# A fused masked attention layer on one core: softmax sums inverted through 32x32 transpositions, the normalization moved to ScalarE, the mask writing split over three engines, and the order of the slots changed

## The chip, the cores and the metric

One core of a Trainium2 chip runs the whole program. The metric is the device time in microseconds (us) of one execution; lower is better. TensorE is PE, VectorE is DVE, ScalarE is ACT, GpSimd is POOL, and SyncE (SP) issues the DMAs.

## The reference

```python
def _layernorm(x, axis=-1, eps=1e-05):
    m = jnp.mean(x, axis=axis, keepdims=True)
    v = jnp.var(x, axis=axis, keepdims=True)
    return (x - m) / jnp.sqrt(v + eps)
...
# x is 16 x 512 x 256, adj 512 x 512 with 1 in 64 entries set; H = 8 heads of HD = 32
h = jnp.maximum(_layernorm(x), 0.0)
q = (h @ Wq + bq).reshape(b, n, H, HD)      # k and v in the same way
scores = jnp.einsum('bqhd,bkhd->bhqk', q, k) / jnp.sqrt(jnp.float32(HD))
scores = scores + (1.0 - adj)[None, None, :, :] * -1000000000.0
attn = jax.nn.softmax(scores, axis=-1)
out = jnp.einsum('bhqk,bkhd->bqhd', attn, v).reshape(b, n, d)
return x + (out @ Wo + bo)
```

All in fp32. The kernel splits fp32 operands into a high and a low part of the type fp32r where it multiplies at the faster rate.

## The kernel before, in words

The 16 batches are worked through one after the other. A batch has two groups (g = 0, 1) of four heads, and a group has four tiles of 128 rows. So there are 32 groups, and each takes four **slots**; a batch has eight (SLOTS = 8). Every engine's program is one loop over slots s, from FIRST_SLOT to LAST_SLOT, and every engine works through its queue in the order written; semaphores tie them together. In a slot these things happen, for different groups at once:

- Maxima. `quad` (PE, L374) computes the raw scores of one row tile for four heads into the four banks ps_max, MAX_AHEAD slots before that group is needed. `maximum` (DVE, L549) adds the mask and takes each row's maximum, one bank at a time. The next `quad` waits for all four of them. After a group's last tile, `split_maxima` (DVE, L561 and L563) splits the maxima, `turn_maxima` (PE) transposes them into ps_max, `take_maxima` (ACT) copies them out and SP puts them into the stacks, the operands of the units.
- Units. `unit` (PE, L428) computes one head's scores, transposed, 128 keys by 512 queries, with mask and maximum in the same accumulation, into one of the two banks ps_prob. There are four units (j = 0 to 3) in a slot, numbered q = 4s + j. Before the matmul the bank must hold the mask: ACT writes it (`seed`, L733), or, where `by_matrix(q)` says so, PE multiplies it in (L424). `exponential` (ACT, L722) then writes the probabilities to SBUF. A bank is free again when the exponential two units before is done. ACT's order in a slot is exponential 0, [take_maxima, high_h], seed 2, exponential 1, exponential 2, seed 0 of the next slot, exponential 3, seed 1 of the next slot.
- Sums and outputs. POOL adds up the probabilities of the four key tiles (L331, 12 adds per group). `attend` (PE, L396) multiplies them with v, two slots behind. In the slot of the last key tile PE also sums over keys with a matrix of ones (L404), 32 equal rows for each head; `invert` (DVE, L606) takes the reciprocal of all 128x512, and `normalize` (DVE, L617) multiplies it in. That is in slots 1 and 5 of a batch.
- Jobs. One job per slot projects something in ps_job: q or k of a half (six matmuls), v of a half (twelve), the output of a half (eight). It is cut into four parts, which stand between the units on PE. The job of a slot waits until the one before has been taken from ps_job: by `high_part` on ACT and `low_part` on DVE for q and k, by `take_v` on ACT for v, by `take_out` on DVE for the output. `JOBS` gives the order by slot, `JOB_OF` which batch it belongs to, counted from the current one.
- Layer norm of the batch two ahead. In slot 0 DVE computes the moments, POOL a reciprocal square root in six small steps (STEPS), in slots 3 and 4 DVE normalizes (L635), in slots 6 and 7 `turn_h` (PE) transposes into ps_max1, `high_h` (ACT) and `low_h` (DVE) write hT_hi and hT_lo. The `quad` of the slot after waits for them.

PE's order in a slot is quad, attend (with the sums), unit 0, turn_maxima, turn_h, job part 0, unit 1, part 1, unit 2, part 2, unit 3, part 3. DVE's order is maximum 0, maximum 1, low_part or take_out, maximum 2, invert, maximum 3, normalize, low_h, split_maxima, layer norm. PE's wait in front of a job, and DVE's for the reciprocal:

```python
if part == 0:
    before, its = job_before(s)
    if before:
        wait(pe, job_taken[before], its + 1)
...
wait(dve, sums_done, n + 1)
dve.reciprocal(inv_sum[:, :], ps_max[0][:, :]).then_inc(inv_ready, 1)
```

Of the kernel before, what the change touches and what calls it, by code (L numbers as in the profile page):

```python
# [14 lines left out]
def gnn_attention(nc, x, adj, Wq, bq, Wk, bk, Wv, bv, Wo, bo, out):  # L15
# [6 lines left out]
    P = 128  # L22
# [26 lines left out]
    with ctx:  # L49
# [20 lines left out]
        pick = sb("pick", [2 * G, G, N])  # L70
# [11 lines left out]
        rstd = sb("rstd", [P, TT])  # L82
        normed = sb("normed", [P, TT, D])
# [19 lines left out]
        inv_sum = sb("inv_sum", [P, N])  # L103
# [49 lines left out]
        seeded = sem("seeded")  # L153
        scores_done = sem("scores_done")
# [3 lines left out]
        sums_done = sem("sums_done")  # L158
        inv_ready = sem("inv_ready")
# [13 lines left out]
        def job_at(s):  # L173

            if s < FIRST_SLOT:
                return None, 0
            b, f = divmod(s, SLOTS)
            j = JOBS[f]
            b += JOB_OF[j[0]]
            return (j, b) if has(b) else (None, 0)  # L180
# [9 lines left out]
        def by_matrix(q):  # L190

            return q < 2 or q % G == G - 1

        def seeds(q):

            return sum(not by_matrix(i) for i in range(q + 1))
# [8 lines left out]
        def _(sp):  # L205
# [5 lines left out]

            load_weight("k", Wk)
            load_weight("q", Wq)
# [11 lines left out]
            for g in range(DT):  # L225
                sp.dma_start(stacks[g][MROW:KROWS, 1, :, :].bitcast(fp32), pick[:, :, :]).then_inc(pick_stacked, 16)
# [56 lines left out]
        def _(pool):  # L283
            def inverse_deviation(b):
# [14 lines left out]
                pool.tensor_tensor(rstd[:, :], rs_guess[:, :], rs_factor[:, :], ALU.mult).then_inc(rs_step, 1)  # L299

# [12 lines left out]
            for i in range(2):  # L313
                pool.wait_ge(pick_ready, i + 1)
                pool.affine_select(out=pick[:, :, :], in_=pick[:, :, :], compare_op=ALU.not_equal, fill=-1.0,
                                   base=-i, pattern=[[-2, G], [0, N]], channel_multiplier=1).then_inc(pick_ready, 1)
# [503 lines left out]
```

## Time and profile before

| what | value |
|---|---|
| median of 3 runs | 868.09 us (860.95 to 870.09) |
| the profiled execution | 866.53 us, of which 864.7 us are the span |
| busy share of the span | PE 83%, DVE 75%, ACT 69%, POOL 65% |
| mean granted clock of PE | 0.917 of 2.4 GHz |
| ACT exponentials (L722) | 512 x 592 ns |
| ACT masks (L733) | 382 x 602 ns |
| DVE maxima (L549) | 512 x 682 ns |
| DVE reciprocals (L606) | 32 x 3353 ns |
| POOL adds (L331) | 384 of 1283 to 1289 ns |

The durations are those of one execution. The starts of DVE instructions overlap a little with the ends of the ones before, so that the distance between starts, and not the duration, says how fast a row of them goes. A start and end of a matmul is partly modelled. "[1.88 <-DVE row_max L549]" behind a row is idle time of that engine before it and what ended it.

### The profile page before, as it was taken

The numbers are of one execution on the slowest core, as the hardware profiler recorded it, in microseconds if no ns is written. First come the engines' busy times: TensorE is split into PE (matmuls) and PEld (weight loads), VectorE is DVE, ScalarE is ACT, GpSimd is POOL, SyncE is SP. The second block draws the span as 40 slices with busy tenths as digits, with TensorE's granted clock in tenths as the row PEclk, the third lists the DMA queues.
The fourth block names the chain that finished last, engine by engine and source line by source line (L and its number), as shares of the span: only waits on it lengthen the run. The fifth ranks groups of instructions, "written<-read, shape, count | busy, mean of one in ns | idle before, by whom it ended". The sixth has DMA issues, their size and how long they took to land.

```text
span 864.7 us, 13581 instructions
## 1 busy us (share of the span) xinstructions
PE 715.3 (83%) x3678; PEld 381.3 (44%) x3678; DVE 646.5 (75%) x1479; ACT 598.1 (69%) x1063; POOL 560.5 (65%) x510
## 2 busy tenths in 40 slices
PE   4668879888987988898788889878888889888874
PEld 4443435444543544454444445445444354544322
DVE  6577888698878778878888777887797786777522
ACT  1247877778686676868787586867678686877670
POOL 4007876667677576757876576777667676866663
PEclk7688999899899899989999798999899998999797
DMA  5342424353342435334242534423253532424310
GB/s 158 78 95 58 109 59 131 75 149 78 87 118 50 123 77 150 77 79 131 58 129 59 147 77 99 123 61 107 64 150 77 149 77 60 106 61 106 74 52 24
DMA packets 64170, 80.85 MB, mean 93 GB/s; under 512 B 9168, under 2 KB 38992, under 8 KB 64080
## 3 DMA queue, kind: packets, MB, share of 16 engines
q1 hardware_dynamic: 64096, 79.99, 38.0%
q8 instruction: 31, 0.51, 0.2%
q14 instruction: 43, 0.35, 0.1%
HBM read 19.01 MB, written 8.39 MB: 32 GB/s over the span
## 4 chain that ended last, share of the span: by engine, by line
issue 32%; POOL 29%; PE 21%; DVE 12%; ACT 4%; DMA 1%; POOLq 0%; SPq 0%; DVEq 0%; ACTq 0%
POOL sums L331 24%; PE ps_prob L428 5%; DVE inv_sum L606 5%; PE ps_job L492 3%; PE ps_attn L396 3%; PE ps_job L477 3%; POOL y L336 2%; PE ps_max L374 2%; ACT probsT L722 2%; PE ps_job L485 2%; DVE masked_out L549 2%; DVE normed L635 2%; POOL rs_guess L289 1%; DVE parts L573 1%; PE ps_max L448 1%
## 5 line engine op out<-in xcount | busy, mean ns | idle before, releaser
L722 ACT ACTIVATE probsT<-ps_prob 128x512 f32<-128x512 f32 x512 | 303.2, 592 | 191.2 <-PE ps_prob L428 178.0
L549 DVE CUSTOM_DVE_ANT_0 masked_out<-ps_max,mask 128x512 f32<-128x512 f32 x512 | 329.6, 682 | 133.9 <-PE ps_max L374 132.7
L331 POOL TENSOR_TENSOR sums<-sums,probsT 128x512 f32<-128x512 f32 x256 | 323.4, 1289 | 76.1 <-ACT probsT L722 75.6
L331 POOL TENSOR_TENSOR sums<-probsT 128x512 f32<-128x512 f32 x128 | 160.0, 1283 | 193.0 <-ACT probsT L722 193.0
L428 PE MATMUL ps_prob<-stacks 104*128 104x512 f32 x512 | 246.0, 482 | 26.4 <-issue 13.1
L733 ACT ACTIVATE ps_prob<-maskT 128x512 f32<-128x512 f32 x382 | 230.0, 602 | 10.8
L428 PEld LDWEIGHTS ps_prob<-stacks 104*128 104x128 f32 x512 | 101.8, 200 | 173.0 <-issue 117.4
L396 PE MATMUL ps_attn<-probsT,v_sb 128*32 128x512 f32 x1024 | 146.6, 647 | 1.3 <-ACT probsT L722 1.3
L606 DVE RECIPROCAL inv_sum<-ps_max 128x512 f32<-128x512 f32 x32 | 107.3, 3353 | 23.6 <-PE ps_max L404 23.6
L374 PE MATMUL ps_max<-parts 32*128 32x512 f32 x512 | 69.5, 530 | 55.5 <-DVE row_max L549 55.1
L492 PE MATMUL ps_job<-wo_raw,attnT 128*128 128x256 f32 x256 | 92.2, 451 | 17.9 <-DVE y L584 7.6
L492 PEld LDWEIGHTS ps_job<-wo_raw,attnT 128*128 128x128 f32 x256 | 55.0, 224 | 39.0 <-DVE y L584 13.0
L374 PEld LDWEIGHTS ps_max<-parts 32*128 32x128 f32 x512 | 27.3, 196 | 98.8 <-issue 94.7
L424 PE MATMUL ps_prob<-maskT,mask_diag 128*128 128x512 f32 x130 | 65.6, 504 | 1.9 <-DMA stacks<-max_rows 1.7
L635 DVE TENSOR_SCALAR normed<-x_in,mean_var,rstd 128x256 f32<-128x256 f32 x64 | 54.3, 890 | 14.9 <-POOL rstd L299 14.9
L477 PE MATMUL ps_job<-hT_hi,wq_hi 128*128 128x512 f32 x64 | 28.2, 440 | 18.7 <-DVE y L584 17.2
L549 DVE DVE_READ_ACCUMULATOR2_ANT row_max<- 128x1 f32 x512 | 42.2, 82 | 0.0
L485 PE MATMUL ps_job<-wv_hi,hT_hi 128*128 128x256 f32 x128 | 39.8, 311 | 0.1
L336 POOL TENSOR_TENSOR y<-y,c_row 128x1024 f32<-128x1024 f32 x16 | 38.3, 2394 | 0.0
L404 PE MATMUL ps_max<-sums,ones 128*32 128x512 f32 x256 | 36.1, 634 | 2.1 <-POOL sums L331 2.1
L396 PEld LDWEIGHTS ps_attn<-probsT,v_sb 128*32 128x32 f32 x1024 | 21.1, 111 | 36.6 <-issue 30.6
L485 PE MATMUL ps_job<-wv_lo,hT_hi 128*128 128x256 f32 x128 | 36.9, 288 | 0.0
(72 smaller groups left out, 756.6 us busy)
## 6 DMA issues: line engine op xcount, KB each, us to landing
stacks<-parts SPq DMA_DIRECT2D x384, 128.0 KB, 2.4
y<-in_x_dram SPq DMA_DIRECT2D x16, 512.0 KB, 3.7
out_dram<-y SPq DMA_DIRECT2D x32, 256.0 KB, 2.7
x_in<-in_x_dram SPq DMA_DIRECT2D x15, 512.0 KB, 4.7
stacks<-max_rows SPq DMA_DIRECT2D x128, 16.0 KB
adj_raw<-in_adj_dram SPq DMA_DIRECT2D x1, 1024.0 KB, 6.8
x_in<-in_x_dram SPq DMA_DIRECT2D x4, 128.0 KB, 2.3
wk_raw<-in_L_gnn_Wk_dram SPq DMA_DIRECT2D x1, 256.0 KB, 3.1
```

The source lines that it names most:

```text
L331: pool.tensor_tensor(sums[g][:, j, :], first, probsT[k][:, j, :], ALU.add).then_inc(added, 1)
L374: mm = pe.matmul(ps_max[j][:, :], part_hi[f"q{g}"][rows, t * P:(t + 1) * P], part_hi[f"k{g}"][rows, :], start=True, stop=True)
L396: mm = pe.matmul(ps_attn[j * HD:(j + 1) * HD, :], v_sb[b % 2][:, k, h * HD:(h + 1) * HD], probsT[k][:, j, :], start=(k == 0), stop=(k == T ...
L424: pe.matmul(dst[:, :], mask_diag[:, :], maskT[:, k, :], start=True, stop=False)
L428: pe.matmul(dst[:, :], stacks[g][:KROWS, 1, j, k * P:(k + 1) * P], stacks[g][:KROWS, 0, j, :], start=False, stop=True, skip_group_check=no ...
L485: mm = pe.matmul(ps_job[:, t * D:(t + 1) * D], (hi, hi, lo)[term][:, d, rows], (w_hi, w_lo, w_hi)[term]["v"][:, d, :], start=(rest == 0), ...
L492: mm = pe.matmul(ps_job[:, t * D:(t + 1) * D], attnT[b % 2][g][:, rows], w_raw["o"][:, g, :], start=(g == 0), stop=(g == DT - 1))
L549: dve.tensor_tensor_reduce(masked_out[j % 2][:, :], ps_max[j][:, :], mask[:, t, :], 1.0, -3e38, ALU.add, ALU.max, row_max[n % DT][:, t, j: ...
L606: dve.reciprocal(inv_sum[:, :], ps_max[0][:, :]).then_inc(inv_ready, 1)
L635: dve.tensor_scalar(normed[:, t, :], x_in[:, t, :], mean_var[:, t, 0:1], rstd[:, t:t + 1], ALU.subtract, ALU.mult).then_inc(normed_ready, 1)
L722: act.activation(probsT[k][:, j, :], ps_prob[q % 2][:, :], ACT.Exp).then_inc(probs_ready, 1)
L733: act.activation(ps_prob[q % 2][:, :], maskT[:, k, :].bitcast(fp32), ACT.Copy, scale=MASK_SCALE).then_inc(seeded, 1)
```

## The change

- `invert` makes three instructions on DVE: a transposition of ps_max0 in blocks of 32x32 (after it the first column of each block holds each query's sum once), a reciprocal of these 16 columns, and a transposition of them, each repeated 32 times, which gives 128x512 again. It stands ahead of maximum 2 now.
- The normalization (L635) is an ACT instruction with scale rstd and bias shift = -mean * rstd, in slots 2 and 3 between seed 0 and exponential 3. POOL has two more small steps for shift.
- Masks: q % 4 == 3 stays with PE, q % 4 == 1 is written by DVE between maximum 0 and maximum 1, the other two by ACT.
- The maxima are computed six slots ahead and turned one slot earlier (after unit 1, in bank 1); turn_h is in slots 4 and 5, after unit 1; the jobs' order is k0, q1, k1, v0, v1, o0, o1, q0, the last for two batches ahead. The x load stands ahead of the stacking of the even groups, POOL's residual in the middle of the even groups. Some repeated waits of one slot are made only once.

```diff
-    MAX_AHEAD = 5
+    MAX_AHEAD = 6
     PV_BEHIND = 2
-    FIRST_SLOT = -10
-    LAST_SLOT = SLOTS * (B + 1) + 4
-    JOBS = ("q0", "k0", "o0", "o1", "q1", "k1", "v0", "v1")
-    JOB_OF = {"q": 1, "k": 1, "o": -1, "v": 1}
+    FIRST_SLOT = -12
+    LAST_SLOT = SLOTS * (B + 1)
+    JOBS = ("k0", "q1", "k1", "v0", "v1", "o0", "o1", "q0")
+    JOB_OF = (1, 1, 1, 1, 1, -1, -1, 2)
+    H_AT = 4
+    SUMS_BEHIND = 5
     WARM_UP = 40
-    STEPS = 6
+    STEPS = 8
...
         def by_matrix(q):
 
-            return q < 2 or q % G == G - 1
+            return q % G == G - 1 or q < 2
+
+        def by_vector(q):
+
+            return q % G == 1 and not by_matrix(q)
...
+        def group_summed(s):
+
+            n, k = divmod(s - SUMS_BEHIND, TT)
+            return n if k == 0 and has_group(n) else None
+
+        def half_h(s):
+
+            b, d = s // SLOTS + 2, s % SLOTS - H_AT
+            return (b, d) if 0 <= d < DT and has(b) else None
+
+        def group_maxima(s):
+
+            n, k = divmod(s + 2, TT)
+            return n if k == 0 and has_group(n) else None
...
@@ sync: the loop over batches
-                if has_group(2 * b + 1) :
+                if has_group(2 * b + 1):
                     stack_up(2 * b + 1)
-                if has_group(2 * b + 1):
                     stack_maxima(2 * b + 1)
+                if has(b + 3):
+                    load_x(b + 3)
                 if has_group(2 * b + 2):
                     stack_up(2 * b + 2)
                 if has(b - 1):
                     store(b - 1, 0)
+                if has_group(2 * b + 2):
+                    stack_maxima(2 * b + 2)
+                if has(b - 1):
                     store(b - 1, 1)
                 if has(b):
                     load_residual(b)
-                if has(b + 3):
-                    load_x(b + 3)
-                if has_group(2 * b + 2):
-                    stack_maxima(2 * b + 2)
@@ gpsimd
+                wait(pool, rs_step, done + 6)
+                pool.tensor_tensor(mean_rstd[:, :], mean_var[:, :, 0], rstd[:, :], ALU.mult).then_inc(rs_step, 1)
+                wait(pool, rs_step, done + 7)
+                pool.tensor_scalar(shift[:, :], mean_rstd[:, :], -1.0, None, ALU.mult).then_inc(rs_step, 1)
...
             for n in range(GROUPS):
+                b, g = divmod(n, DT)
+                if g == 0 and has(b + 2):
+                    inverse_deviation(b + 2)
                 for k in range(1, TT):
                     for j in range(G):
                         add(n, k, j)
-                    if n % DT == 0 and k == 2 and has(n // DT + 2):
-                        inverse_deviation(n // DT + 2)
-                if n % DT == 1:
-                    residual(n // DT)
+                    if k == 1 and g == 0 and has(b - 1):
+                        residual(b - 1)
+            residual(B - 1)
@@ tensor: the loop over slots
             for s in range(FIRST_SLOT, LAST_SLOT):
                 quad(s)
                 attend(s)
+                add_up(s)
                 unit(s, 0)
+                job(s, 0)
+                unit(s, 1)
                 turn_maxima(s)
                 turn_h(s)
-                job(s, 0)
-                unit(s, 1)
                 job(s, 1)
@@ vector
+            def seed(s, j):
+
+                q = s * G + j
+                if not 0 <= q < GROUPS * TT * G or not by_vector(q):
+                    return
+                wait(dve, probs_ready, q - 1)
+                dve.tensor_scalar(ps_prob[q % 2][:, :], maskT[:, q // G % TT, :].bitcast(fp32), MASK_SCALE, None,
+                                  ALU.mult).then_inc(vector_seeded, 1)
...
                 wait(dve, sums_done, n + 1)
-                dve.reciprocal(inv_sum[:, :], ps_max[0][:, :]).then_inc(inv_ready, 1)
+                wait(dve, inv_cols_ready, n)
+                dve.transpose(sum_cols[:, :, :].rearrange("p c i -> p (c i)"), ps_max[0][:, :]).then_inc(sums_turned, 1)
+                dve.wait_ge(sums_turned, n + 1)
+                wait(dve, inv_ready, n)
+                dve.reciprocal(inv_cols[:, :], sum_cols[:, :, 0]).then_inc(inv_cols_ready, 1)
+                dve.wait_ge(inv_cols_ready, n + 1)
+                wait(dve, attn_ready, n)
+                dve.transpose(inv_sum[:, :, :],
+                              inv_cols[:, :].unsqueeze(2).to_broadcast([P, N // HD, HD])).then_inc(inv_ready, 1)
...
             for s in range(FIRST_SLOT, LAST_SLOT):
                 maximum(s, 0)
+                seed(s, 1)
                 maximum(s, 1)
...
                 low_part(s)
                 take_out(s)
+                invert(s)
                 maximum(s, 2)
-                invert(s)
                 maximum(s, 3)
                 normalize(s)
                 low_h(s)
@@ scalar
+            def norm(b, tiles):
+                wait(act, rs_step, (b + 1) * STEPS)
+                for d in range(DT):
+                    wait(act, h_done[d], b)
+                for t in tiles:
+                    act.activation(normed[:, t, :], x_in[:, t, :], ACT.Identity, bias=shift[:, t:t + 1],
+                                   scale=rstd[:, t:t + 1]).then_inc(normed_ready, 1)
+
+            def layer_norm(s):
+                b, f = s // SLOTS + 2, s % SLOTS
+                if has(b) and b > 0 and f in (2, 3):
+                    norm(b, (2 * f - 4, 2 * f - 3))
...
             for s in range(FIRST_SLOT, LAST_SLOT):
                 high_part(s)
                 take_v(s)
                 exponential(s, 0)
+                seed(s, 2)
+                exponential(s, 1)
                 take_maxima(s)
                 high_h(s)
-                seed(s, 2)
-                exponential(s, 1)
-                seed(s, 3)
                 exponential(s, 2)
                 seed(s + 1, 0)
+                layer_norm(s)
                 exponential(s, 3)
-                seed(s + 1, 1)
```

## Rows read from the trace of the kernel before

**Rows 1.** Timeline of PE, one batch: start us, duration us, engine, line, operation; only L374.
```profile
402.75 0.50 PE L374 MATMUL ps_max<-parts 32*128 32x512 f32 x4
...
407.92 0.51 PE L374 MATMUL ps_max<-parts 32*128 32x512 f32 x4
...
415.51 0.50 PE L374 MATMUL ps_max<-parts 32*128 32x512 f32 x4 [1.88 <-DVE row_max L549]
...
420.95 0.51 PE L374 MATMUL ps_max<-parts 32*128 32x512 f32 x4
...
426.34 0.51 PE L374 MATMUL ps_max<-parts 32*128 32x512 f32 x4
...
432.29 0.51 PE L374 MATMUL ps_max<-parts 32*128 32x512 f32 x4
...
439.84 0.50 PE L374 MATMUL ps_max<-parts 32*128 32x512 f32 x4 [1.85 <-DVE row_max L549]
...
445.00 0.51 PE L374 MATMUL ps_max<-parts 32*128 32x512 f32 x4
...
450.18 0.50 PE L374 MATMUL ps_max<-parts 32*128 32x512 f32 x4
```

**Rows 2.** Timeline, the k0 slot from 407.92: sums, reciprocal, fourth maximum.
```profile
409.33 1.06 PE L404 MATMUL ps_max<-sums,ones 128*32 128x512 f32 x8
...
411.35 3.35 DVE L606 RECIPROCAL inv_sum<-ps_max 128x512 f32<-128x512 f32 x1
...
414.62 0.63 DVE L549 CUSTOM_DVE_ANT_0 masked_out<-ps_max,mask 128x512 f32<-128x512 f32 x1
```

**Rows 3.** Timeline, the o0 slot from 415.51: first maximum, low_part, job.
```profile
416.06 0.69 DVE L549 CUSTOM_DVE_ANT_0 masked_out<-ps_max,mask 128x512 f32<-128x512 f32 x1 [0.20 <-PE ps_max L374]
...
417.28 0.75 DVE L573 SCALAR_TENSOR_TENSOR parts<-ps_job,bk_col,parts 128x512 fp32r<-128x512 f32 x1
...
418.08 0.70 PE L492 MATMUL ps_job<-wo_raw,attnT 128*128 128x256 f32 x2 [0.63 <-DVE parts L573]
```

**Rows 4.** Timeline of PE: job and mask in the q1 slot, job in the v0 slot.
```profile
429.67 0.51 PE L477 MATMUL ps_job<-hT_hi,wq_hi 128*128 128x512 f32 x1 [0.78 <-DVE y L584]
...
431.43 0.47 PE L424 MATMUL ps_prob<-maskT,mask_diag 128*128 128x512 f32 x1
...
442.41 0.38 PE L485 MATMUL ps_job<-wv_hi,hT_hi 128*128 128x256 f32 x1
```

**Rows 5.** Timeline of PE: unit 0 in the q0 slot and in the o0 slot.
```profile
404.66 0.47 PE L428 MATMUL ps_prob<-stacks 104*128 104x512 f32 x1 [0.42 <-issue]
...
416.95 0.50 PE L428 MATMUL ps_prob<-stacks 104*128 104x512 f32 x1
```

**Rows 6.** The source view of L606: ns least/median/most, first and last start.
```profile
L606 DVE RECIPROCAL inv_sum<-ps_max x32: 3351/3352/3359, 87.0 to 850.7; 128x512 f32<-128x512 f32 x32
```

**Rows 7.** Windows: length, busy us (instructions) of five engines, granted clock, DMA share, GB/s.
```profile
459.53:462.94 3.41, 1.54 (x7) 0.80 (x6) 3.41 (x4) 3.27 (x7) 3.41 (x4) 1.00 0.10 23
462.94:466.35 3.41, 3.40 (x14) 1.28 (x15) 2.91 (x9) 0.18 (x1) 1.04 (x1) 0.50 0.00 0
```

**Rows 8.** The source views of L561 and L563, the two halves of split_maxima.
```profile
L561 DVE CAST max_cols<-row_max x32: 164/176/1290, 50.7 to 815.1; 128x16 fp32r<-128x16 f32 x32
...
L563 DVE TENSOR_TENSOR max_cols<-row_max,max_cols x32: 175/662/1243, 50.9 to 815.3; 128x16 fp32r<-128x16 f32 x32
```

**Rows 9.** Groups by line and shape: busy us, mean ns, idle before.
```profile
L733 ACT ACTIVATE ps_prob<-maskT 128x512 f32<-128x512 f32 x382 | 230.0, 602 | 10.8
...
L635 DVE TENSOR_SCALAR normed<-x_in,mean_var,rstd 128x256 f32<-128x256 f32 x64 | 54.3, 890 | 14.9 <-POOL rstd L299 14.9
...
L746 ACT ACTIVATE parts<-ps_job,bq_col 128x512 fp32r<-128x512 f32 x32 | 21.5, 672 | 2.4 <-PE ps_job L477 2.4
```

**Rows 10.** Timeline of DVE, the program's beginning and its end.
```profile
7.78 6.45 DVE L635 TENSOR_SCALAR normed<-x_in,mean_var,rstd 128x256 f32<-128x256 f32 x4 [2.69 <-POOL rstd L299]
...
850.70 3.36 DVE L606 RECIPROCAL inv_sum<-ps_max 128x512 f32<-128x512 f32 x1 [14.26 <-PE ps_max L404]
```

More of the change, by code:

```diff
@@ L69, in gnn_attention @@
         c_row = sb("c_row", [P, D])
[L70 removed]
+        pick = sb("pick", [2 * G, G, P])
         x_in = sb("x_in", [P, TT, D])
@@ L190, in by_matrix, with vector_seeds @@
         def by_matrix(q):
-            return q < 2 or q % G == G - 1
+            return q % G == G - 1 or q < 2
+        def by_vector(q):
+            return q % G == 1 and not by_matrix(q)
         def seeds(q):
-            return sum(not by_matrix(i) for i in range(q + 1))
+            return sum(not by_matrix(i) and not by_vector(i) for i in range(q + 1))
+        def vector_seeds(q):
+            return sum(by_vector(i) for i in range(q + 1))
+        def group_summed(s):
[7 more added lines that the diff above has]
+            return n if k == 0 and has_group(n) else None
         def adds(n, k, j):
@@ L225, in _ @@
             for g in range(DT):
-                sp.dma_start(stacks[g][MROW:KROWS, 1, :, :].bitcast(fp32), pick[:, :, :]).then_inc(pick_stacked, 16)
+                for k in range(TT):
+                    sp.dma_start(stacks[g][MROW:KROWS, 1, :, k * P:(k + 1) * P].bitcast(fp32),
+                                 pick[:, :, :]).then_inc(pick_stacked, 16)
             def load_x(b):
@@ L398, in attend, with add_up @@
                 mm.then_inc(attn_done, 1)
-                if k == TT - 1:
-                    wait(pe, added, adds(n, TT - 1, G - 1))
-                    guest(s, 0)
-                    for j in range(G):
-                        mm = pe.matmul(ps_max[0][j * HD:(j + 1) * HD, :], ones[:, :], sums[g][:, j, :],
-                                       start=True, stop=True)
-                    mm.then_inc(sums_done, 1)
+            def add_up(s):
+                n = group_summed(s)
+                if n is None:
+                    return
+                wait(pe, added, adds(n, TT - 1, G - 1))
+                guest(s, 0)
+                for j in range(G):
+                    mm = pe.matmul(ps_max[0][j * HD:(j + 1) * HD, :], ones[:, :], sums[n % DT][:, j, :],
+                                   start=True, stop=True)
+                mm.then_inc(sums_done, 1)
             def unit(s, j):
@@ L431, in turn_maxima @@
             def turn_maxima(s):
-                n = s // TT + 1
-                if s % TT == TT - 1 and has_group(n):
-                    wait(pe, max_lo_ready, n + 1)
-                    guest(s, 0)
-                    pe.transpose(ps_max[0][:, :P], max_cols[n % DT][:, :, :, :].rearrange("p t i c -> p (t i c)"),
-                                 ident[:, :]).then_inc(max_turned, 1)
+                n = group_maxima(s)
+                if n is None:
+                    return
+                wait(pe, max_lo_ready, n + 1)
+                guest(s, 1)
+                pe.transpose(ps_max[1][:, :P], max_cols[n % DT][:, :, :, :].rearrange("p t i c -> p (t i c)"),
+                             ident[:, :]).then_inc(max_turned, 1)
             def turn_h(s):
-                b, d = s // SLOTS + 2, s % SLOTS - 6
-                if d < 0 or not has(b):
+                if not half_h(s):
                     return
+                b, d = half_h(s)
                 guest(s, 1)
@@ L587, in low_h @@
             def low_h(s):
-                b, d = s // SLOTS + 2, s % SLOTS - 6
-                if d < 0 or not has(b):
+                if not half_h(s):
                     return
+                b, d = half_h(s)
                 wait(dve, h_hi_ready[d], b + 1)
@@ L662, in _ @@
             aggregate(0, TT - 1)
-            norm(0, range(TT))
             dve.wait_ge(loaded["Wq"], 16)
@@ L719, in exponential @@
                     wait(act, attn_done, (n - 1) * TT + k + 1)
-                if n > 0:
-                    wait(act, added, adds(n - 1, max(k, 1), j))
+                if j == 0 and n > 0:
+                    wait(act, added, adds(n - 1, max(k, 1), G - 1))
                 act.activation(probsT[k][:, j, :], ps_prob[q % 2][:, :], ACT.Exp).then_inc(probs_ready, 1)
@@ L760, in high_h @@
             def high_h(s):
-                b, d = s // SLOTS + 2, s % SLOTS - 6
-                if d < 0 or not has(b):
+                if not half_h(s):
                     return
+                b, d = half_h(s)
                 wait(act, h_done[d], b + 1)
```

106 lines of the change are left out of this document (53 added, 53 removed).

## The prediction

> **What bounds the kernel now.** I read the page first, then the timeline of one batch, then the waits inside it. No engine is full by the page (PE 83% of the span, DVE 75%, ACT 69%, POOL 65%), and the chain that ended last is mostly POOL adds and "issue", which is an artefact of following semaphores back; so the order of the instructions has to be read from the timeline. The unit of that order is the slot, and a slot begins with the four L374 matmuls. Their starts over one batch give the slot lengths [rows 1]: 5.17 (job q0), 7.59 (k0), 5.44 (o0), 5.39 (o1), 5.95 (q1), 7.55 (k1), 5.16 (v0), 5.18 (v1), together 47.43 us. The reader is to see that two slots are 2.1 to 2.4 us longer than the rest. They are the two with the reciprocal: DVE starts it 3.43 us into the slot, holds it for 3.35, and only then does the fourth maximum, 0.89 before the next L374 can start [rows 2].
>
> The other slots hang on a chain, not on an engine's load. DVE starts its first maximum 0.55 after L374, one maximum follows the other by 0.61, then low_part runs 0.75, and PE, which stands in order, begins the job at 2.57 [rows 3]. Unit 1 is behind the job part, its exponential behind unit 1, TensorE's mask of unit 3 behind that exponential: in the q1 slot 1.76 from the job to that mask, 2.62 to the next L374 [rows 1 and 4]. For an o job this rest is 2.87 (5.44 less 2.57), for a v job 2.59 (starting at 2.57 in the v0 slot) [rows 1 and 4]. Two slots also lose time in front of unit 0, which waits for the stacked maxima: 1.91 into the slot against the usual 1.44 [rows 5].
>
> The batch of 47.43 ran at the full clock by the page's slices. Over the whole run the 32 reciprocals lie 763.7 us apart in 31 steps [rows 6], 49.27 per batch. The difference, 1.84, I put down to the stretches at a granted clock of 0.5 (1.2 GHz). The one shown follows the end of a reciprocal's slot, where PE was busy 1.54 us of 3.41 [rows 7].
>
> **The change, part by part.** Positions 0 to 7 now hold k0, q1, k1, v0, v1, o0, o1, q0.
>
> Inversion. Removed: 3.35. Added on DVE: a transposition of 128x512 out of PSUM, a reciprocal of 128x16, a transposition of 128x512 in SBUF, each waiting for the one before. The reciprocal's price by its own row is 6.5 ns per element, 0.1 for 16; I take the 0.18 of the smallest DVE rows, which the same 16 columns took [rows 2 and 8]. No transposition is in the trace. Its lower bound is a DVE pass over 512 columns, 0.61; its upper is 3.35, the slowest pass of that shape; I take 0.69, as low_part's 0.75 and the maxima's 0.69 are the nearest passes from PSUM [rows 2 and 3]. The sum is 0.69 + 0.05 + 0.18 + 0.05 + 0.61 = 1.58. The Trainium skill gives 311 ns for 128x128 in bf16 (VectorE: DVE Perf Modes, "The three transpose paths"), a price no row here shows; an estimate from it and one element per cycle for the other 384 columns is 0.71, and by it the sum would be the same within 0.1.
>
> Masks. ACT loses eight of 24 masks in a batch, DVE gains eight (position j = 1 of each slot) between its first and second maximum. A pass of 512 columns costs 0.61 there [rows 3]; less than 0.5 or more than 0.75 has no row of that width. This is the dear part: low_part and take_out stand behind it, the job behind them, so the job starts at 0.55 + 3 x 0.61 + 0.75 + 0.05 = 3.18 and not at 2.57, in the six slots with such a step (positions 0, 1, 2, 3, 6, 7). ACT's saving of 0.6 per mask [rows 9] lies beside this chain: its only mask in it, that of unit 2, remains.
>
> Normalization on ACT. DVE loses four passes of 0.89 on average [rows 9], which in the q1 slot delayed the first maximum by 0.8 and so the job to 3.33 [rows 4]. ACT gains four of 256 columns in positions 2 and 3; between half and the whole of 0.67, the 512 column Identity [rows 9], I take 0.40. They stand ahead of the slot's last exponential, and DVE's new mask in the next slot waits for just that exponential, with the maxima and low_part queued behind it. Two passes and the copy of max_rows, under half a pass, make the exponential end 1.7 us into position 3 and the job start at 3.76.
>
> Earlier maxima (six slots ahead, turned a slot earlier): the wait of [rows 5] goes, 0.47 in two slots. The transposition of the maxima now comes after unit 1 on PE; I take 0.25, half of an L374's 0.50 [rows 1].
>
> SP: the x load goes ahead of one group's stacking and waits for the norms of position 3; the stacking then starts in position 4 and is wanted in position 0, so four slots cover its twelve DMAs. POOL's two added small steps fall where it waits for exponentials. The eight small pick loads are in the prologue. Each at nothing.
>
> Slots after. Position 0: 3.18 + 2.62 = 5.80. Position 1, bound by DVE: 2.38 + 0.66 + 1.58 + 0.61 + 0.89 = 6.12. There attnT (0.61) and the two max_cols writes follow the fourth maximum; their least is 0.34, their medians sum to 0.84, their longest to 2.5 [rows 8], when they meet POOL's adds. So DVE is 0.15 to 0.65 late for position 2: job at 3.33 to 3.83, + 2.62 + 0.25 = 6.20 to 6.70, taken 6.50. Position 3: 3.76 + 2.59 = 6.35 (5.77 if the norms don't delay). Position 4: no job waits for DVE; unit 0's exponential starts at about 1.98 (unit 0 at 1.44, 0.54 later), then come ACT's mask, exponential 1 and hT_hi, four passes of 0.6, and hT_lo of 0.69: the slot ends at 5.2, taken 5.45 as position 3's late norms push ACT. Position 5: second maximum ends at 2.38, the sums (1.41 into the slot, 1.06 long [rows 2]) are there at 2.52; + 1.58 + 2 x 0.61 + 0.61 (attnT) + 0.69 (hT_lo) + 0.05 = 6.67. Position 6 (job o1, rest 2.87): 6.25 to 6.8, taken 6.45. Position 7: 3.11 + 2.62 = 5.73. Sum 49.1, from 47.7 (all low ends) to 49.5, against 47.43.
>
> The two long slots win 1.5 and 0.9; the other six pay more than that back.
>
> Clock. The longest gaps of PE shrink, but the wait for the job becomes 1.2 to 1.9 us in six slots. Between nothing and the 1.84 of before I take 1.2, since positions 2 and 3 still leave gaps like those of [rows 7]. Period 50.3, + 1.0 on 49.27, x 16 = + 16.
>
> Ends. The last inversion lies open on the path, DVE having waited 14.26 us for its sums: 3.35 becomes 1.58, - 1.8 [rows 10]. The first four norms, 6.45 us beside POOL's setup, become 1.6 on ACT [rows 10]: between 0 and - 4.85, since one more slot now runs ahead of the first group; taken - 2.
>
> 866.5 + 16 - 1.8 - 2 = 878.7 for a profiled execution; the median of the runs is 1.6 above it, so 880.
>
> **Rivals.** *The clock stays up.* With no slot of 7.6 us left, none of the drops after a reciprocal occurs. Then 49.1 replaces 49.27: - 3 - 4 gives 861; with the low ends of positions 2, 3, 4 and 6 it is 840. For it: the drop shown follows a reciprocal [rows 7]. Against: more idle time per batch, spread wider. The Trainium skill speaks for this one (TensorE: Matmul & The Clock Gate, Part 1): the throttled state is the default and activity lifts it; the trace agrees as far as the 0.50 follows the idle stretch.
>
> *DVE's mask is hidden.* If ACT's load and not DVE's chain set the short slots, these stay as they are, and the batch is 47.43 - 1.5 - 0.9 - 0.6 (the late first maximum of the q1 slot) = 44.4, 45.6 with 1.2 for the clock: 866.5 - 59 - 4, about 805. Against: PE's wait in front of the job ends with low_part, to 0.05 [rows 3], and the v1 slot, where no job waits on DVE, is no shorter than the others only because ACT's hT_hi and max_rows stand before its mask.
>
> *Slower: the transpositions are dear.* They lie on DVE in positions 1 and 5, which DVE bounds. Each 0.1 us more costs 0.4 per batch, 6.4 us in the run. At 1.3 each the time is 919, and from 0.9 each it is above 890 even where the rest comes out as forecast. Against it: no DVE pass of 512 columns but the reciprocal takes over 0.75. Nothing in the trace excludes it.
>
> *The change does nothing of its kind* (the masks of DVE wait for ACT so that the order is as before) is part of the forecast's position 3.
>
> **How the numbers follow.** Forecast 0.50 (868 to 895), clock stays up 0.30 (840 to 870), mask hidden 0.08, dear transpositions 0.12. One per cent is what a measurement of this kernel can tell from no change, 859.4 to 876.8. Slower: 0.41 of the forecast and the 0.12. Same: 0.09 of the forecast and 0.11 of the clock case. Faster: 0.19 of the clock case and 0.08. The range 848 to 904 leaves out the 0.08, half of the fast tail of the clock case and most of the 0.12.
>
> **What would show it.** Right: DVE's TENSOR_SCALAR into ps_prob between two maxima at 0.61; the job 3.1 to 3.2 after L374 in positions 0 and 7, and 3.3 to 4.0 in 2 and 3; positions 1 and 5 at 6.1 and 6.7; PE's wait named as low_part or take_out. Wrong: a job start near 2.6; transpositions longer than 0.75; a granted clock of 0.98 or more, or one below 0.90; an exponential that ends less than 1.2 into position 3.

## The result and the profile after

931.71 us (median), against 864.52 for the kernel before, measured together with it: a ratio of 1.077, 95% interval [1.067, 1.087]. One of the four runs of the changed kernel took 1471 us, nothing shows why, and the ratio leaves it out; the other three lie between 929.86 and 932.9. Slower, as forecast, but by 67 us and not by 13, far outside the range. The profiled execution took 929.86, its span is 927.8, the mean granted clock 0.893 (0.917 before).

The page of the kernel after, part 1:

```profile
PE 726.6 (78%) x3678; PEld 398.3 (43%) x3678; DVE 642.0 (69%) x1606; ACT 556.1 (60%) x1000; POOL 564.9 (61%) x542
```

Every engine is busy for a smaller share than before. Nothing is fuller; something waits longer. The same view as [rows 1], the starts of quad (L414 now), from position 0 (k0) to the next position 0. A time with a plus sign, here and below, is counted from the start of the slot's quad:

```profile
435.27 0.51 PE L414 MATMUL ps_max<-parts 32*128 32x512 f32 x4
...
441.07 0.51 PE L414 MATMUL ps_max<-parts 32*128 32x512 f32 x4
...
447.31 0.51 PE L414 MATMUL ps_max<-parts 32*128 32x512 f32 x4 [0.45 <-DVE row_max L598]
...
456.17 0.73 PE L414 MATMUL ps_max<-parts 32*128 32x512 f32 x4
...
462.13 0.51 PE L414 MATMUL ps_max<-parts 32*128 32x512 f32 x4
...
467.65 0.51 PE L414 MATMUL ps_max<-parts 32*128 32x512 f32 x4
...
474.48 0.50 PE L414 MATMUL ps_max<-parts 32*128 32x512 f32 x4 [0.78 <-DVE hT_lo L650]
...
484.22 0.51 PE L414 MATMUL ps_max<-parts 32*128 32x512 f32 x4
...
489.88 0.51 PE L414 MATMUL ps_max<-parts 32*128 32x512 f32 x4
```

| position | 0 | 1 | 2 | 3 | 4 | 5 | 6 | 7 | sum |
|---|---|---|---|---|---|---|---|---|---|
| forecast, full clock | 5.80 | 6.12 | 6.50 | 6.35 | 5.45 | 6.67 | 6.45 | 5.73 | 49.1 |
| after | 5.80 | 6.24 | 8.86 | 5.96 | 5.52 | 6.83 | 9.74 | 5.66 | 54.6 |

Six slots came out within 0.4. The miss is in positions 2 and 6, the slots that follow an inversion. Position 2 in the timeline of all engines:

```profile
445.93 3.75 POOL L368 TENSOR_TENSOR sums<-probsT 128x512 f32<-128x512 f32 x3
...
446.97 0.69 DVE L679 TENSOR_TENSOR attnT<-ps_attn,inv_sum 128x512 f32<-128x512 f32 x1
...
447.57 0.92 DVE L619 CAST max_cols<-row_max 128x16 fp32r<-128x16 f32 x1
...
448.52 1.20 DVE L621 TENSOR_TENSOR max_cols<-row_max,max_cols 128x16 fp32r<-128x16 f32 x1
...
449.64 0.68 DVE L598 CUSTOM_DVE_ANT_0 masked_out<-ps_max,mask 128x512 f32<-128x512 f32 x1
...
450.25 0.68 DVE L607 TENSOR_SCALAR ps_prob<-maskT 128x512 f32<-128x512 f32 x1
450.85 0.68 DVE L598 CUSTOM_DVE_ANT_0 masked_out<-ps_max,mask 128x512 f32<-128x512 f32 x1
...
451.45 0.74 DVE L631 SCALAR_TENSOR_TENSOR parts<-ps_job,bq_col,parts 128x512 fp32r<-128x512 f32 x1
...
452.25 0.50 PE L524 MATMUL ps_job<-hT_hi,wk_hi 128*128 128x512 f32 x1 [2.99 <-DVE parts L631]
```

Read it from the quad at 447.31. The two small instructions of split_maxima, 16 columns each, hold DVE from 447.57 to 449.64, 2.07 us. The three POOL adds of this stretch, 1.25 each, end at about 447.2, 448.4 and 449.7: the cast (at 448.49) ends with the second, the subtraction (at 449.72) with the third. DVE's first maximum so starts 2.33 after quad and not 0.55 [rows 3]; mask, second maximum and low_part follow at the usual 0.6, and PE gets its job at +4.94. Of the slot, PE spends 2.99 in this one wait.

What the clock did in positions 2 and 6, windows of the kernel after (columns as in [rows 7]):

```profile
449.88:453.29 3.41, 1.04 (x5) 0.87 (x6) 3.41 (x9) 0.66 (x3) 3.36 (x2) 1.00 0.00 0
453.29:456.70 3.41, 3.41 (x12) 2.04 (x10) 0.12 (x2) 2.82 (x6) 2.55 (x2) 0.50 0.06 12
...
477.18:480.59 3.41, 1.84 (x5) 1.46 (x6) 2.73 (x8) 0.65 (x2) 1.21 (x1) 0.50 0.22 77
480.59:484.01 3.42, 3.42 (x10) 2.49 (x8) 0.00 (x0) 2.19 (x5) 2.55 (x2) 0.50 0.05 10
```

In position 2, while DVE is full and PE busy for 1.04 of 3.41, the granted clock is still 1.00. It is 0.50 (1.2 GHz) in the next stretch, when the work that PE waited for is there, so all but the job's first microsecond runs at half rate, with PE busy all the time. In position 6 the stretch in which the job starts (478.75) is at 0.50 as a whole, and so is the next. From the batch whose position 2 starts at 118.67 on this recurs in each batch, at the same two slots.

The source rows that answer to [rows 6] and [rows 8]:

```profile
L661 DVE STREAM_TRANSPOSE sum_cols<-ps_max x32: 702/717/718, 89.9 to 914.2; 128x512 f32<-128x512 f32 x32
...
L667 DVE STREAM_TRANSPOSE inv_sum<-inv_cols x32: 711/712/715, 91.0 to 915.3; 128x512 f32<-128x512 f32 x32
...
L619 DVE CAST max_cols<-row_max x32: 165/807/933, 50.3 to 880.1; 128x16 fp32r<-128x16 f32 x32
...
L621 DVE TENSOR_TENSOR max_cols<-row_max,max_cols x32: 175/1198/1202, 50.5 to 880.3; 128x16 fp32r<-128x16 f32 x32
```

The transpositions cost what I took (0.69). The medians of the split rose from 0.18 and 0.66 to 0.81 and 1.20. At the two ends of the program, answering to [rows 10]:

```profile
8.99 2.07 ACT L828 ACTIVATE normed<-x_in,shift,rstd 128x256 f32<-128x256 f32 x4 [1.71 <-POOL shift L336]
...
914.25 0.72 DVE L661 STREAM_TRANSPOSE sum_cols<-ps_max 128x512 f32<-128x512 f32 x1 [7.06 <-PE ps_max L448]
915.00 0.25 DVE L664 RECIPROCAL inv_cols<-sum_cols 128x16 f32<-128x16 f32 x1
915.29 0.71 DVE L667 STREAM_TRANSPOSE inv_sum<-inv_cols 128x512 f32<-128x512 f32 x1
```

### The profile page after: what moved, and what is told of

Read it like the earlier page. It is cut to its first block and busy times, and to the rows that moved or that the text cites. A ratio compares the mean times of both kernels' runs of the same rounds, so it can differ in the third digit from the quotient of the medians.

```text
span 927.8 us, 12939 instructions
## 1 busy us (share of the span) xinstructions
PE 726.6 (78%) x3678; PEld 398.3 (43%) x3678; DVE 642.0 (69%) x1606; ACT 556.1 (60%) x1000; POOL 564.9 (61%) x542
## 5 line engine op out<-in xcount | busy, mean ns | idle before, releaser
L598 DVE CUSTOM_DVE_ANT_0 masked_out<-ps_max,mask 128x512 f32<-128x512 f32 x512 | 337.6, 682 | 216.5 <-PE ps_max L414 216.4
L474 PEld LDWEIGHTS ps_prob<-stacks 104*128 104x128 f32 x512 | 107.4, 210 | 138.3 <-issue 112.3
L779 ACT ACTIVATE ps_prob<-maskT 128x512 f32<-128x512 f32 x255 | 153.5, 602 | 8.2
L436 PE MATMUL ps_attn<-probsT,v_sb 128*32 128x512 f32 x1024 | 140.3, 621 | 0.7 <-issue 0.7
L539 PE MATMUL ps_job<-wo_raw,attnT 128*128 128x256 f32 x256 | 103.6, 501 | 36.3 <-DVE y L642 33.6
L607 DVE TENSOR_SCALAR ps_prob<-maskT 128x512 f32<-128x512 f32 x127 | 87.5, 689 | 25.9 <-ACT probsT L768 25.9
L414 PE MATMUL ps_max<-parts 32*128 32x512 f32 x512 | 69.0, 526 | 19.8 <-DVE hT_lo L650 12.6
L539 PEld LDWEIGHTS ps_job<-wo_raw,attnT 128*128 128x128 f32 x256 | 60.6, 255 | 54.6 <-DVE y L642 39.1
L524 PE MATMUL ps_job<-hT_hi,wk_hi 128*128 128x512 f32 x64 | 32.2, 503 | 65.9 <-DVE parts L631 65.9
L414 PEld LDWEIGHTS ps_max<-parts 32*128 32x128 f32 x512 | 27.2, 196 | 65.9 <-issue 59.9
L524 PEld LDWEIGHTS ps_job<-hT_hi,wk_hi 128*128 128x128 f32 x64 | 12.9, 202 | 77.2 <-DVE parts L631 76.4
L532 PEld LDWEIGHTS ps_job<-wv_hi,hT_hi 128*128 128x128 f32 x128 | 25.4, 199 | 41.7 <-DVE parts L631 24.2
```

The costliest lines, as they stand in the source:

```text
L414: mm = pe.matmul(ps_max[j][:, :], part_hi[f"q{g}"][rows, t * P:(t + 1) * P], part_hi[f"k{g}"][rows, :], start=True, stop=True)
L436: mm = pe.matmul(ps_attn[j * HD:(j + 1) * HD, :], v_sb[b % 2][:, k, h * HD:(h + 1) * HD], probsT[k][:, j, :], start=(k == 0), stop=(k == T ...
L474: pe.matmul(dst[:, :], stacks[g][:KROWS, 1, j, k * P:(k + 1) * P], stacks[g][:KROWS, 0, j, :], start=False, stop=True, skip_group_check=no ...
L524: mm = pe.matmul(ps_job[:, :], weight[:, d, cols], moving[:, d, :], start=(i == 0), stop=(i == 5))
L532: mm = pe.matmul(ps_job[:, t * D:(t + 1) * D], (hi, hi, lo)[term][:, d, rows], (w_hi, w_lo, w_hi)[term]["v"][:, d, :], start=(rest == 0), ...
L539: mm = pe.matmul(ps_job[:, t * D:(t + 1) * D], attnT[b % 2][g][:, rows], w_raw["o"][:, g, :], start=(g == 0), stop=(g == DT - 1))
```

## The experiments

"After with" and "before with" say which kernel was edited. Each ratio is to the kernel before, measured together with that run (868.09, 867.68 or 870.57). A quiet batch is one without a half-rate stretch.

**a1: after with DVE's masks back on ACT.**

```diff
-            return q % G == 1 and not by_matrix(q)
+            return False
...
                 exponential(s, 3)
+                seed(s + 1, 1)
```

> The changed kernel, but ACT writes DVE's masks again (three in four by ACT, as before the change). Theory: DVE's mask stands in front of low_part and so of the job; without it the job starts 0.6 us earlier in six slots of eight, and the two slots bound by DVE shrink by 0.6 each. Per batch about 4.4 less of 53.2, so 931 - 70 = about 862, in any case 850 to 885. Rival (ACT's load is what counts, and its relief was worth something): 925 or more.

908.52 us, 1.053 [1.045, 1.060]. A miss: without the mask the changed kernel is still 40 us slower than before. So the mask, which my sum had as the dear part, is 23 of the 67 us here, and that is a balance of gain and cost: with the mask back on ACT position 4 grew from 5.5 to 6.1. In position 2 the split took 1.21 + 1.20, the first maximum came at +2.62, the slot 8.34; position 6 took 9.30. Position 5 was unchanged (6.84), and a row of a1 says why:

```profile
460.29 0.72 DVE L661 STREAM_TRANSPOSE sum_cols<-ps_max 128x512 f32<-128x512 f32 x1 [0.66 <-PE ps_max L448]
```

There DVE waits 0.66 for the sums, which DVE's mask otherwise fills: in position 5 the mask is free. In position 1 it costs 0.27 (5.97 without it, 6.24 with it).

**a2: after with matmuls of zeros in PE's wait of positions 2 and 6.** `fill` makes eight matmuls of a probabilities tile with a matrix of zeros, which add zero to ps_attn.

```diff
                 unit(s, 0)
+                fill(s)
                 job(s, 0)
```

> The changed kernel with work added: in positions 2 and 6, between unit 0 and the job, PE multiplies zeros with the probabilities eight times and adds them to ps_attn, some 2 us in which it waited for DVE. Theory: the two stretches at a granted clock of 0.5 per batch follow from PE's long idle time in front of the job in these two positions; with the gap filled the clock stays at 1.00 there and the batch loses 3 to 3.6 of its 54.6 us: 931 - 50 = about 880. Rival (the clock falls for another reason, or the added work costs its own time): 931 or more, up to 960.

886.28 us, 1.030 [1.021, 1.039]; clock 0.968. As expected. PE has more to do and the kernel is 45 us faster than after. Positions 2 and 6 in its timeline:

```profile
428.39 0.51 PE L417 MATMUL ps_max<-parts 32*128 32x512 f32 x4 [0.45 <-DVE row_max L614]
...
430.27 1.92 PE L452 MATMUL ps_attn<-probsT,zeros 128*32 128x512 f32 x16
...
433.34 0.50 PE L539 MATMUL ps_job<-hT_hi,wk_hi 128*128 128x512 f32 x1 [1.15 <-DVE parts L647]
...
436.00 0.51 PE L417 MATMUL ps_max<-parts 32*128 32x512 f32 x4
...
454.82 0.50 PE L417 MATMUL ps_max<-parts 32*128 32x512 f32 x4 [0.78 <-DVE hT_lo L666]
```

The job still starts at +4.95, so the zeros delay nothing; the slot is 7.61 instead of 8.86, and position 6 is 7.24 instead of 9.74. This batch takes 51.36, with a granted clock of 1.00 from end to end, and 11 of 13 batches lie within 0.03 of 51.35 (the other two are 52.4). This is the clean sum that my 49.1 has to be held against, and it says that the clock is 3.3 per batch in after (54.69 less 51.35). The Trainium skill (TensorE: Matmul & The Clock Gate, Part 1) has the throttled state as the default that activity lifts; this pair of runs agrees.

**a3: after with DVE's mask behind low_part and take_out.**

```diff
                 maximum(s, 0)
-                seed(s, 1)
                 maximum(s, 1)
...
                 take_out(s)
+                seed(s, 1)
                 invert(s)
```

> The changed kernel with DVE's mask after low_part and take_out and not before the second maximum. Same work on every engine. Theory: the job starts at 2.57 in place of 3.18 after the slot's start; unit 1 then waits for the mask (done at about 3.2) and follows about 0.4 earlier than now: six slots of eight, 2.4 per batch, about 893. Rival (what costs is DVE's added 0.6 and not its place): within 5 us of 931.

889.88 us, 1.032 [1.024, 1.040]. As expected. Taking the mask from in front of the job wins 42 us, more than taking it off DVE altogether (a1). Positions 7 and 0 fell from 5.66 and 5.80 to 5.2 and 5.4; position 2 stayed at 8.4 to 9.3.

**a4: after with the split one slot later,** the maxima turned one slot later too.

```diff
-            n, k = divmod(s + 2, TT)
+            n, k = divmod(s + 1, TT)
...
                 take_out(s)
+                split_maxima(s - 1)
                 invert(s)
```

> The changed kernel with split_maxima one slot later, behind low_part and take_out, and the maxima turned one slot later. Theory: the split meets POOL's adds and takes 2 us, which in positions 2 and 6 stand in front of the first maximum and so of the job; moved, the two slots lose 1.3 us each, the clock's drops there become fewer, and the wait for the stacked maxima comes back (0.5 twice): about 885 (870 to 905). Rival (DVE's lateness comes from what stands before the split, or is hidden): 925 or more.

943.42 us, 1.087 [1.077, 1.097]. A miss by 58. The split was cheaper in position 6 (0.96 and 0.18) but not in position 2 (1.72 and 1.20 in the batch at 403.26), and it no longer stands in front of the first maximum: positions 2 and 6 fell to 7.3 and 7.6. But unit 0 of positions 4 and 0 now starts late. Its operand holds the stacked maxima, which PE turns behind job part 0 and unit 1 of the slot before. Unit 0 in a4:

```profile
416.37 0.51 PE L414 MATMUL ps_max<-parts 32*128 32x512 f32 x4
...
419.84 0.47 PE L474 MATMUL ps_prob<-stacks 104*128 104x512 f32 x1 [1.97 <-issue]
```

It starts 3.47 after quad instead of 1.44. The cost moved from positions 2 and 6 to 0 and 4 (7.8, and 7.1 to 8.2). The profile names no releaser for this wait; that it is the stacked maxima is read from the order, the turning having started only at 414.51, 3.99 into the slot before. By this reading the six slots ahead are not slack: they are used up by a turning that comes late in its slot.

**a6: after with the split's two instructions on POOL,** after the adds of key tile 1.

```diff
@@ vector: split_maxima removed
@@ gpsimd
                     for j in range(G):
                         add(n, k, j)
+                    if k == 1:
+                        split(n + 1)
```

> The changed kernel with the two small instructions of split_maxima on POOL, behind its adds of the position, and off DVE. Theory: on DVE they take 2 us because each waits for an add of POOL, and they stand between the normalization of the sums and the first maximum of positions 2 and 6, the two slots that grew most. On POOL they wait for nobody's port and the turn after unit 1 still finds them done: positions 2 and 6 lose 1.9 and 1.4 us, and with their idle time the clock's drops mostly go, so 850 (820 to 880). Rival (the lateness of DVE in these positions costs nothing but by the clock, or POOL is late with the maxima): 885 or more.

859.37 us, 0.988 [0.981, 0.995]. As expected: 72 us off after, by moving two instructions of 16 columns. Position 2 in a6:

```profile
424.22 0.50 PE L428 MATMUL ps_max<-parts 32*128 32x512 f32 x4 [0.43 <-DVE row_max L612]
...
424.77 0.69 DVE L612 CUSTOM_DVE_ANT_0 masked_out<-ps_max,mask 128x512 f32<-128x512 f32 x1 [0.21 <-PE ps_max L428]
...
426.55 0.20 POOL L382 CAST max_cols<-row_max 128x16 fp32r<-128x16 f32 x1
...
426.83 0.23 POOL L384 TENSOR_TENSOR max_cols<-row_max,max_cols 128x16 fp32r<-128x16 f32 x1
...
427.40 0.50 PE L538 MATMUL ps_job<-hT_hi,wk_hi 128*128 128x512 f32 x1 [1.23 <-DVE parts L631]
...
430.05 0.51 PE L428 MATMUL ps_max<-parts 32*128 32x512 f32 x4
```

On its own engine the pair takes 0.43, not 2.07; the first maximum is at +0.55, the job at +3.18 (my figure for an undelayed slot with a mask, 3.18), the slot 5.83. Now position 3 shows the wait that I had forecast for it: DVE's mask waits 0.68 for the exponential behind ACT's norms, and the job starts at +3.94 (I had 3.76). In after it was hidden behind position 2. Five of 13 batches are quiet and take 48.4 to 48.5; the others take 49.5 to 52.5.

**a7: after with a3 and a2 together.**

> The changed kernel with DVE's mask behind low_part and take_out, and the added multiplications by zero in positions 2 and 6, both at once. Theory: the two causes are different ones (place of the mask 41, clock 45 us), so they add up, but for the share of the clock that the first has already given back: 850 (842 to 862). Rival (one and the same cause): 880 or more.

861.53 us, 0.991 [0.988, 0.994]. At the upper edge of what was expected; most batches take 49.2, which is 2.2 less than a2's at full clock: so much is the mask's place worth without the clock. The two savings mostly add up (42 and 45 alone, 70 together).

**b1: before with the inversion alone.** The reciprocal of 128x512 is replaced by the three instructions, and the quad that writes ps_max again waits for the first of them only, as in after; order and masks stay.

> The kernel before with nothing changed but the inversion: two transpositions and a reciprocal of 16 columns in place of the reciprocal of 512. Theory: the two slots of 7.6 us shrink to about 5.8 and the drops of the clock after them mostly go: 47.43 - 3.6 + 0.5 in place of 49.27 per batch, - 1.8 at the end, about 785 (range 780 to 810). Rival (the inversion is off the path, or the transpositions meet POOL's adds): 855 to 870.

826.52 us (before 868.09): 5% faster, where I expected 785. Three of the four runs took 826.0 to 828.22 at a clock of 0.911 to 0.913, the fourth 813.68 at 0.935. The inversion is so worth 42 us by the median and 54 by the lowest time, and the shares of b3 and b5 below, counted from the median, have the same doubt of 13. The profile is of a run of 826.0: its quiet batch takes 44.31, but in 12 of 13 the clock falls in slot 4, behind DVE's norms. b1 there, the timeline of DVE and the windows:

```profile
451.85 2.63 DVE L648 TENSOR_SCALAR normed<-x_in,mean_var,rstd 128x256 f32<-128x256 f32 x2 [1.44 <-POOL rstd L303]
454.40 0.68 DVE L553 CUSTOM_DVE_ANT_0 masked_out<-ps_max,mask 128x512 f32<-128x512 f32 x1
```

```profile
452.35:455.76 3.41, 1.74 (x13) 0.34 (x9) 3.41 (x7) 2.09 (x4) 3.41 (x4) 1.00 0.59 124
455.76:459.17 3.41, 2.81 (x7) 2.23 (x8) 2.42 (x7) 0.60 (x1) 1.08 (x1) 0.51 0.94 205
```

Slot 4 takes 8.80 with the half-rate stretch and 5.95 without; the batch 47.8 against 44.3. Shortening the kernel did not keep the clock up.

**b3: b1 with about 1 us of zero matmuls in slot 4.**

> The kernel before with the new inversion, and in slot 4 of each batch, between unit 0 and the job, four matmuls of zeros added to ps_attn (1 us of PE's idle time there). Theory: the inversion alone gave only half of what its slots won, because PE's idle time in slot 4 (DVE's normalization waits behind POOL's adds) brings one stretch of the half clock in each batch; filled, the batch takes 44.4 and not 47.8: about 780 (775 to 795). Rival (the drop comes from elsewhere): 826 or more.

796.63 us, 0.920 [0.913, 0.926]; clock 0.961; 1.6 us above the range that I had given. The batch is 45.24: the zeros cost 0.9 in slot 4 and save the 3.5.

**b5: b1 with the norms on ACT,** in slots 3 and 4.

> The kernel before with the new inversion and the normalization on ACT, in slots 3 and 4, nothing else. Theory: DVE's first maximum in slot 4 no longer waits behind norms that wait for POOL; the slot takes 5.4 to 5.5 and not 5.95, and its idle time no longer brings the clock down: 43.9 to 44.5 per batch, 772 to 790. Rival (ACT's added 0.5 us per pass costs as much as DVE wins, since ACT writes three masks in four here): 820 or more.

788.0 us, 0.909 [0.902, 0.916]. As expected. DVE's norms were what opened the gap; without them the clock is 0.963 with no filler.

**b6: b5 with the norms in slots 2 and 3** and POOL's square root before its adds of key tile 2.

```diff
-                    if n % DT == 0 and k == 2 and has(n // DT + 2):
+                    if n % DT == 0 and k == 1 and has(n // DT + 2):
...
-                if has(b) and b > 0 and f in (3, 4):
-                    norm(b, (2 * f - 6, 2 * f - 5))
+                if has(b) and b > 0 and f in (2, 3):
+                    norm(b, (2 * f - 4, 2 * f - 3))
```

> The kernel before with the new inversion and the normalization on ACT, now in slots 2 and 3, and POOL's inverse deviation behind its first four adds. Theory: slot 5 still takes 6.98 us because ACT's norms of slot 4 make high_part late, and low_part and the inversion behind it on DVE; from slots 2 and 3 no high_part follows, slot 5 takes 6.0, the batch 43.6 in place of 44.6: about 772 (766 to 780). Rival (the deviation isn't ready in slot 2, and ACT waits): 788 or more.

777.0 us, 0.895 [0.891, 0.900]: the best kernel of the study, with two of the change's four parts and the old order. The source rows of its split, and one split in the timeline:

```profile
L571 DVE CAST max_cols<-row_max x32: 163/175/1299, 47.3 to 728.1; 128x16 fp32r<-128x16 f32 x32
...
L573 DVE TENSOR_TENSOR max_cols<-row_max,max_cols x32: 175/177/1203, 47.5 to 729.4; 128x16 fp32r<-128x16 f32 x32
```

```profile
357.00 0.17 DVE L571 CAST max_cols<-row_max 128x16 fp32r<-128x16 f32 x1
357.04 5.00 POOL L341 TENSOR_TENSOR sums<-sums,probsT 128x512 f32<-128x512 f32 x4 [0.34 <-ACT probsT L743]
...
357.20 1.15 DVE L573 TENSOR_TENSOR max_cols<-row_max,max_cols 128x16 fp32r<-128x16 f32 x1
```

The same two instructions on the same engine. The cast takes 0.17 or 0.18 in 31 of 32 groups. The subtraction is 0.18 in 17 groups and 1.15 or more in the 15 where an add of POOL runs beside it, which the median of 177 ns hides. Here that costs nothing: it ends at 358.35, and the first maximum of the next slot starts at +0.56, as it does without it.

**b2: before with DVE's mask alone,** between the first and the second maximum.

> The kernel before with nothing changed but one mask in four given to DVE, between its first and second maximum. Theory: 0.6 us in front of low_part, take_out and the reciprocal, in slots 1 to 6 of the batch: 47.43 + 3.7 and 1.8 to 3.6 for the clock in place of 49.27, so 925 to 955. Rival (relief of ACT is worth something): 865 or less.

929.05 us, 1.072 [1.064, 1.081]. As expected: +61, though ACT is relieved of 127 masks. An o0 slot in b2:

```profile
387.78 0.51 PE L382 MATMUL ps_max<-parts 32*128 32x512 f32 x4 [2.02 <-DVE row_max L559]
...
390.95 1.22 PE L502 MATMUL ps_job<-wo_raw,attnT 128*128 128x256 f32 x2 [1.23 <-DVE parts L592]
```

The job starts at +3.17 and not at +2.57 [rows 3], and here it meets the half clock as well.

**b7: b6 with DVE's mask behind low_part and take_out.**

> The same as b6_norm_earlier with one mask in four given to DVE, behind low_part and take_out. Theory: ACT is not what bounds the slots, and the mask still stands in front of unit 1 (done at 3.2 against 3.0 of the job part) and of the reciprocal's slots' last two maxima: 0.6 in two slots and 0.2 in four, 2.0 per batch more: 800 (785 to 815). Rival (relieving ACT is worth something once the other waits are gone): 765 or less.

798.09 us, 0.919 [0.914, 0.923]. As expected in size: even behind the job's release the mask costs 21 us (the batch is 45.2 instead of 43.9). But the wait is not the one that I had named. The slot of v1 alone grew by 1.03 (6.21 against 5.18), of which the next gave back 0.45, and there it is the split again:

```profile
456.24 0.51 PE L392 MATMUL ps_max<-parts 32*128 32x512 f32 x4
...
456.72 1.21 DVE L592 TENSOR_TENSOR max_cols<-row_max,max_cols 128x16 fp32r<-128x16 f32 x1
```

Behind the mask the cast starts half a microsecond later than in b6 and meets POOL's adds as well (0.86), the subtraction ends at 457.93, DVE's first maximum starts at +1.61 and the job at +3.38, where b6 has +0.56 and +2.33.

## Why the prediction was right in its sign and wrong in its size

**The account of parts.** Before 868; with the inversion 826 (-42, or -54 by b1's lowest time); with the norms on ACT 788 (-38, or -26); with the new order 908 (a1, +120; the norms are in slots 2 and 3 there and in 3 and 4 in b5, and against b6 it is +131); with DVE's masks 932 (+23). Two parts were worth 80 us, more than the 62 that the "mask hidden" rival promised for the whole change, and the order ate them. My sum had the order at a few tenths per batch.

**The account of a batch.** Taken from 13 batches (quads at 120.70 and 769.19 before, 118.67 and 829.60 after) the period went from 49.88 to 54.69, + 4.81, which is 62 of the span's 63 us. Full-clock batches are 47.05 before (373.90 to 420.95) and 51.35 in a2, so slots account for + 4.3 and the clock for + 0.5 (2.8 to 3.3). I had + 1.7 and - 0.6.

- *Right.* The job at 3.18 in slots with DVE's mask (after: 438.44 less 435.27 is 3.17; b2 3.17; a6 3.18); position 1 bound by DVE (6.12, measured 6.24), position 5 (6.67, 6.83), positions 0, 4, 7 within 0.07; transpositions at 0.69 (measured 0.71); the ACT wait of position 3 (seen in a6). A norm on ACT was 0.54 and not 0.40, without consequence in after. The estimate of 0.71 for a transposition, worked out from the Trainium skill (VectorE: DVE Perf Modes, "The three transpose paths"), agrees with the measured 0.71.
- *Wrong, first step:* "So DVE is 0.15 to 0.65 late for position 2". I priced the two max_cols writes by their medians in the kernel before, though I named the 2.5 of the case in which they meet POOL's adds. Whether they meet them, and whether it matters, is set by their place: in after the cast took 0.79 to 0.93 in 28 of 32 groups and the subtraction 1.2 in 30; in b6 the cast met an add in one group and the subtraction in 15, at a place where it delays no maximum. The lateness is 1.78 (2.33 less 0.55). Position 2 at full clock is 7.61 against 6.50, position 6 7.24 against 6.45; that is 1.9 of the 2.25 by which the clean sum missed. a6 confirms it by removal: 5.83 and 6.08.
- *Wrong, second step:* "Between nothing and the 1.84 of before I take 1.2". It was 3.3. This follows in part from the first: PE's wait in position 2 is 2.99, longer than the 1.9 I had. But b1 shows that it is a fault of its own. I took the half-rate stretches for a cost of the 3.35 reciprocal; with it gone, b1 had one in nearly every batch, behind another DVE stretch of 2.6. And 1.84 was low to begin with: the period from first to last reciprocal includes the short batches at the ends, the steady one gives 2.8.
- *Luck in the sign.* Where the split delays nothing (a6) the period is 49.95, close to my 50.3, but before has 49.88 and not 49.27, and the kernel is 1% faster than before (0.988), not 1.5% slower. What made after slower was largely the step that I had wrong. The cost that I did foresee, the mask in front of the job, is real (2.2 per batch at full clock, a7 against a2), but the inversion and the norms pay for it.
- *The ends:* - 3.8 forecast, + 0.6 measured (up to the quad at 118.67, - 2.0; from the last batch's first quad to the end, 98.2 instead of 95.5). The front came as taken. At the back the inversion itself is 1.6 shorter (1.8 forecast), but from the last batch's first quad to it it is 84.7 instead of 81.5, with one slot more in between as the quads run six slots ahead, and behind it 11.8 instead of 10.6.

**The rivals.** "The clock stays up" is refuted (0.893). "Mask hidden" is refuted by b2 and a3. "Dear transpositions" is refuted by the rows and by b1. My expectation for a1 shows that I held the mask for the main cause even after the result; it was not.

**What stays open.** The + 120 of the new order is not split further than this: moving the split away (a6) gives back 72 with the clock that goes with it, and a4 shows that the place of turn_maxima matters. What order alone would cost with neither effect was not run. Nor is it shown why a quiet batch turns up now and then (b1's at 402.42, five of 13 in a6).

## What to carry to other kernels

Before an instruction is priced by its row, ask what the *other* queues do at its new place: a cast with a median of 0.18 can take 0.9 there and a subtraction of 0.18 can take 1.2, and two such instructions in front of a chain cost more (72 us, a6) than the 3.35 us pass that the change removed was worth (42 to 54, b1). Cost a reordering by laying out every engine's queue at the new place, POOL's too. And try the parts of a large change one by one in the old order: here two of the parts in the old order, with POOL's square root moved, made the kernel 10% faster, and all together 8% slower.

## What the runs showed of the hardware

- The split's two DVE instructions, 16 columns from SBUF to SBUF, last until POOL's running add ends (after: 0.92 and 1.20 at 447.57 and 448.52, ending with POOL's second and third add). DVE's maxima and masks, with PSUM on one side, keep their 0.6 beside such adds. Not every instruction from SBUF to SBUF waits: the second transposition (L667) took 711 to 715 ns in all 32 groups, with a POOL instruction beside each. On POOL itself the split takes 0.20 and 0.23. The Trainium skill (SBUF — State Buffer, "Who interferes with whom") describes an exclusive lock of a port pair that DVE and GpSimd share, under which the second to issue blocks until the first finishes; the rows of the split agree.
- A half-clock stretch comes *behind* PE's idle time, on the work it waited for (in position 6 it is already there 1.5 us before that work starts), and it locks to the batch: b1 had one every 47.8 us in 12 of 13 batches, after two every 54.6.
- Multiplying zeros in idle time made a kernel faster: after by 45 us (a2), b1 by 30 (b3; 17 against b1's lowest time). Removing the idle time does the same without the zeros (b5, clock 0.963) and is better.
- A wait costs more than its length where the clock falls behind it: a6 took 2.9 us per batch off the slots at full clock (51.35 to 48.43), and 4.7 off the period (54.69 to 49.95, over 13 batches).
